# Windowed attention with a convolution: where the scores, Q and V live, and who takes the root

## What was changed

VectorE gets windows 0 to 3 and GpSimd 4 to 7, where they alternated. ScalarE writes V transposed into a tile of its own, and Q of VectorE's windows into PSUM (`QP`). The scores (`SP`) and the summed product (`AP`) live in PSUM, with a copy of GpSimd's scores in SBUF (`SG`). The banks for projections become three, where there were four and four more. VectorE and GpSimd wait for the whole front ("l"), no longer for Q, K and V alone. The convolution's addition moves behind the next "qk". In the tail the weights and bias are centred once, the bias is added by a matmul, ScalarE squares from PSUM and takes a square root, and VectorE takes the reciprocal with one correction step, where GpSimd raised to the power -1/2.

```diff
+    OWN = 4
-    Q = [k.alloc([8, 8, 24]) for _ in range(3)]
+    Q = [k.alloc([8, 8, 16]) for _ in range(3)]
+    VT = [k.alloc([8, 8, 8]) for _ in range(3)]
...
-    R, R4, RB = k.banks(0, 4), k.banks(4, 1, 4), k.banks(0, 4, 2)
+    R, RB = k.banks(0, 3), k.banks(0, 4, 2)
+    AP = k.bank(3)[:, 0, :]
+    SP = [k.bank(4 + j)[:, 0, :].rearrange("p (w i j) -> p w i j", w=8, i=8) for j in range(2)]
+    QP = [k.bank(6 + j)[:, 0, 0:64 * OWN].rearrange("p (w i c) -> p w i c", w=OWN, i=8) for j in range(2)]
...
                 yield "qk", n
+            if n >= 2:
+                yield "lepe", n - 2
...
# TensorE, front of groups 8 to 15
-                r = R4.take("q", n, by=((act, "q", n),))
-                for il in range(8):
-                    t = k.mm(r[:, il // 2, 192 * (il % 2):192 * (il % 2) + 192], col(il), BD[:, 1, 0:192], True, True)
...
+                for i2 in range(4):
+                    r = R.take("q", n, i2, by=((act, "qkv", n, i2),))
+                    for j in range(2):
+                        t = k.mm(r[:, 192 * j:192 * j + 192], col(2 * i2 + j), BD[:, 1, 0:192], True, True)
+                    t.then_inc(*pe.done("q", n, i2))
                 r = R.take("l", n, by=((act, "l", n),))
...
# TensorE, tail
-                    k.mm(o, YT2[:, h, c0:c1:4], BP[:, 1, :], False, True)
+                    k.mm(o, YT2[:, h, c0:c1:4], BP[:, 1, :], False, False)
+                    k.mm(o, ONE[0:1], LB[0:1, 0, 256 * h:256 * h + 256], False, True)
...
# ScalarE, front of groups 8 to 15
+                for i2 in range(4):
+                    act.wait_ge(pe, "q", n, i2)
+                    for j in range(2):
+                        i = 2 * i2 + j
+                        qkv = R.of("q", n, i2)[:, 192 * j:192 * j + 192].rearrange("p (w c) -> p w c", c=24)
+                        nc.scalar.activation(q[:, :, i, :], qkv[:, :, 0:16], ACT.Copy).then_inc(*act.done("qk", n))
+                        nc.scalar.activation(qp[:, :, i, :], qkv[:, 0:OWN, 0:8], ACT.Copy).then_inc(*act.done("q", n))
+                        nc.scalar.activation(vt[:, :, :, i], qkv[:, :, 16:24], ACT.Copy).then_inc(*act.done("v", n))
+                    act.also("qkv", n, i2)
...
             elif what == "soft":
                 act.wait_ge(dve, "centred", n)
-                nc.scalar.activation(sf, sf, ACT.Exp, scale=SCL).then_inc(*act.done("e", n))
+                act.wait_ge(pool, "av", n - 2)
+                nc.scalar.activation(SP[n % 2], SP[n % 2], ACT.Exp, scale=SCL).then_inc(*act.done("exp", n))
+                act.wait_ge(act, "exp", n)
+                nc.scalar.activation(SG[n % 2], SP[n % 2][:, OWN:8], ACT.Copy).then_inc(*act.done("e", n))
...
# VectorE
             if what == "qk":
-                dve.wait_ge(act, "q", n)
+                dve.wait_ge(act, "l", n)
...
-                for w in range(1, 8, 2):
-                    nc.vector.tensor_tensor(pv[:, w], q[:, w, :, 0:8].unsqueeze(2).to_broadcast([P, 8, 8, 8]),
+                for w in range(OWN):
+                    nc.vector.tensor_tensor(pv[:, w], QP[n % 2][:, w].unsqueeze(2).to_broadcast([P, 8, 8, 8]),
...
-                    nc.vector.tensor_tensor(pv[:, w], S[n % 2][:, w].unsqueeze(2).to_broadcast([P, 8, 8, 8]),
-                                            q[:, w, :, 16:24].rearrange("p j c -> p c j").unsqueeze(1).to_broadcast([P, 8, 8, 8]),
-                                            ALU.mult).then_inc(*dve.done("av", n))
+                    nc.vector.tensor_tensor(pv[:, w], SP[n % 2][:, w].unsqueeze(2).to_broadcast([P, 8, 8, 8]),
+                                            VT[n % 3][:, w].unsqueeze(1).to_broadcast([P, 8, 8, 8]), ALU.mult).then_inc(*dve.done("av", n))
...
# GpSimd's products change in the same way, with SG for S; in its tail:
-                nc.gpsimd.tensor_tensor(m[:, 3, :], m[:, 2, :], k.nhalf, ALU.pow).then_inc(*pool.done("yrstd", rl))
+                nc.gpsimd.tensor_tensor(y, y, LB[:, 2, :], ALU.add).then_inc(*pool.done("yb", rl))
# ScalarE, tail
+                nc.scalar.activation(sm[rl % 4][:, 1, :], sm[rl % 4][:, 0, :], ACT.Sqrt).then_inc(*act.done("ystd", rl))
```

More of the change, by code:

```diff
@@ L1106, in l1_attn @@
     mark = k.off
-    Q = [k.alloc([8, 8, 24]) for _ in range(3)]
+    Q = [k.alloc([8, 8, 16]) for _ in range(3)]
+    VT = [k.alloc([8, 8, 8]) for _ in range(3)]
     PR = [k.alloc([4096]) for _ in range(2)]
-    S, AA = ([k.alloc([8, 8, 8]) for _ in range(2)] for _ in range(2))
+    SG, AA = [k.alloc([8 - OWN, 8, 8]) for _ in range(2)], [k.alloc([8, 8, 8]) for _ in range(2)]
     A2 = [k.alloc([8, 16, 8]) for _ in range(2)]
@@ L1112, in l1_attn @@
     mz = [k.alloc([3, 64]) for _ in range(2)]
+    assert k.off <= k.W
     k.off = mark
@@ L1196, in col @@
                     return XT[:, c, group(sset, il) * P:group(sset, il) * P + P]
-                r = R4.take("q", n, by=((act, "q", n),))
-                for il in range(8):
-                    t = k.mm(r[:, il // 2, 192 * (il % 2):192 * (il % 2) + 192], col(il), BD[:, 1, 0:192], True, True)
-                    if il % 2:
-                        t.then_inc(*pe.done("q", n, il // 2))
+                for i2 in range(4):
[3 more added lines that the diff above has]
+                    t.then_inc(*pe.done("q", n, i2))
                 r = R.take("l", n, by=((act, "l", n),))
@@ L1227, in tensor @@
         pe.wait_ge(act, "yt", NJ - 1, 1)
-        pe.wait_ge(dma, "bp")
+        pe.wait_ge(dve, "attn", NJ - 1)
+        pe.wait_ge(dve, "centred weights")
         for s, rl in skew(16, LAGS):
@@ L1251, in scalar @@
                 act.wait_ge(pool, "a2", n - 3)
+                if n >= 2:
+                    act.wait_ge(dve, "qk", n - 2)
+                vt, qp = VT[n % 3], QP[n % 2]
                 if n < 8:
@@ L1255, in scalar @@
                             act.wait_ge(pe, "q", n, t2, c2)
-                            w0 = 4 * t2 + 2 * c2
+                            w = slice(4 * t2 + 2 * c2, 4 * t2 + 2 * c2 + 2)
                             v = R.of("q", n, t2, c2).rearrange("p (w n) -> p w n", w=2)
[L1258 to L1261, removed]
+                            qkv = v[:, :, 0:192].rearrange("p w (i c) -> p w i c", c=24)
@@ new lines, in scalar @@
+                            nc.scalar.activation(q[:, w], qkv[:, :, :, 0:16], ACT.Copy).then_inc(*act.done("qk", n))
+                            if w.stop <= OWN:
+                                nc.scalar.activation(qp[:, w], qkv[:, :, :, 0:8], ACT.Copy).then_inc(*act.done("q", n))
+                            nc.scalar.activation(vt[:, w].rearrange("p w c j -> p w j c"), qkv[:, :, :, 16:24], ACT.Copy).then_inc(
+                                *act.done("v", n))
+                            nc.scalar.activation(le[:, w].rearrange("p w i c -> p w (i c)"), v[:, :, 192:256], ACT.Copy).then_inc(
+                                *act.done("l", n, t2, c2))
@@ L1273, in scalar @@
                 act.wait_ge(dve, "centred", n)
-                sf = S[n % 2].rearrange("p w i j -> p (w i) j")
-                nc.scalar.activation(sf, sf, ACT.Exp, scale=SCL).then_inc(*act.done("e", n))
+                act.wait_ge(pool, "av", n - 2)
+                nc.scalar.activation(SP[n % 2], SP[n % 2], ACT.Exp, scale=SCL).then_inc(*act.done("exp", n))
+                act.wait_ge(act, "exp", n)
+                nc.scalar.activation(SG[n % 2], SP[n % 2][:, OWN:8], ACT.Copy).then_inc(*act.done("e", n))
             elif what == "back" and n < 8:
@@ L1290, in scalar @@
             if s == 0:
-                act.wait_ge(dve, "yc", rl)
-                act.wait_ge(dve, "tn", rl - 4)
-                nc.scalar.activation(Z[rl % 4], Y[rl % 4], ACT.Square).then_inc(*act.done("ysq", rl))
+                act.wait_ge(pe, "r", rl)
+                act.wait_ge(dve, "yss", rl - 4)
+                nc.scalar.activation(Z[rl % 4], RB.of("r", rl)[:, 0, :], ACT.Square).then_inc(*act.done("ysq", rl))
+            elif s == 1:
+                act.wait_ge(dve, "yvar", rl)
+                act.wait_ge(dve, "yn", rl - 4)
+                nc.scalar.activation(sm[rl % 4][:, 1, :], sm[rl % 4][:, 0, :], ACT.Sqrt).then_inc(*act.done("ystd", rl))
     def xcol(copy, i, **kw):
@@ L1319, in vector @@
         nc.vector.tensor_tensor(l0[:, 0:7], l0[:, 0:7], BD1[:, 0:7], ALU.add).then_inc(*dve.done("consts"))
+        dve.wait_ge(dma, "bp")
+        dve.wait_ge(dma, "lb")
+        for w, name in ((BP.rearrange("p b (x c) -> p (b x) c", c=16), "weights"), (LB[:, 0, :].rearrange("p (x c) -> p x c", c=16), "bias")):
+            mean = mz[0].rearrange("p a b -> p (a b)")[:, 0:32]
+            dve.settle()
+            nc.vector.tensor_reduce(mean, w, AX.X, ALU.add).then_inc(*dve.done())
+            dve.settle()
+            nc.vector.tensor_scalar(mean, mean, 1.0 / 16, None, ALU.mult).then_inc(*dve.done())
+            dve.settle()
+            nc.vector.tensor_tensor(w, w, mean.unsqueeze(2).to_broadcast([P, 32, 16]), ALU.subtract).then_inc(
```

(67 more changed lines are left out.)

## The program it belongs to

```python
def _branch(q, k, v, cw, cb, H_sp, W_sp, Hg, Wg):
    scale = hd ** (-0.5)                      # hd = 8
    ...
    lepe = lax.conv_general_dilated(vimg, cw, (1, 1), [(1, 1), (1, 1)], ...)   # per channel
    lepe = lepe + cb[None, :, None, None]
    ...
    attn = jax.nn.softmax(part(q) * scale @ jnp.swapaxes(part(k), -1, -2), axis=-1)
    out = attn @ vw + lepe
...
qkv = (tok @ qkv_w).reshape(B, -1, 3, C)
x1 = _branch(q[..., :h], k[..., :h], v[..., :h], conv_w0, conv_b0, 1, SPLIT, Hg, Wg)
x2 = _branch(q[..., h:], k[..., h:], v[..., h:], conv_w1, conv_b1, SPLIT, 1, Hg, Wg)
att = jnp.concatenate([x1, x2], axis=-1) @ proj_w + proj_b
mu = att.mean(-1, keepdims=True)
var = ((att - mu) ** 2).mean(-1, keepdims=True)
normed = (att - mu) * lax.rsqrt(var + EPS) * ln_w + ln_b
tok = tok + normed
```

## The kernel as it stood

| | before |
|---|---|
| time, median of 3 (range) | 5605.07 us (5598.99 to 5613.82) |
| time of the profiled execution | 5610.99 us |
| its span | 5609.8 us |
| from one group's Exp to the next, early and late groups | 27.7 us |
| one step of the tail | 7.89 us |
| VectorE busy from 1725 to 1930 us | 204.03 of 205.00 us |
| GpSimd busy in the same stretch | 139.87 us |
| TensorE busy in it, granted clock | 122.38 us, 0.53 of full |

### One profiled run, no edit

The page is one execution under the profiler, slowest core; times in us unless marked ns, Lnnn a source line. Parts: engine busy times, 40 slices in busy tenths (PEclk is TensorE's granted clock), DMA queues, the critical chain, the costliest instruction groups (busy, mean ns, idle before and its releaser), DMA issues. The chain is left out here.

```text
span 5609.8 us, 65661 instructions
## 1 busy us (share of the span) xinstructions
PE 4543.3 (81%) x23080; PEld 2446.9 (44%) x23080; DVE 3249.2 (58%) x5548; ACT 1619.9 (29%) x3040; POOL 1853.4 (33%) x1796
## 2 busy tenths in 40 slices
PE   7996889899965654268799988876999998797687
PEld 5772222344433543145433333333555554343465
DVE  5866777677739996688545556653333332455532
ACT  1113666311111110256422222221111111354332
POOL 1223221001116667345301111355555554111411
PEclk9997999999985556689999999887999999898698
DMA  4320000100000000310001111015999987101000
GB/s 141 94 72 8 2 2 2 72 1 0 0 10 0 0 0 0 84 59 1 27 25 30 56 31 43 16 39 140 233 238 237 217 210 164 35 1 42 2 1 30
DMA packets 156613, 331.83 MB, mean 59 GB/s; under 512 B 26017, under 2 KB 39841, under 8 KB 154722
## 3 DMA queue, kind: packets, MB, share of 16 engines
q1 hardware_dynamic: 109314, 227.07, 13.1%
q0 software_dynamic: 46976, 100.56, 9.0%
HBM read 377.88 MB, written 79.30 MB: 81 GB/s over the span
## 5 line engine op out<-in xcount | busy, mean ns | idle before, releaser
L204 PE MATMUL ps<-arena 128*128 128x512 f32 (+17 forms) x18760 | 3979.4, 452 | 629.9 <-DMA arena<-in_L_gamma 83.4
L204 PEld LDWEIGHTS ps<-arena 128*128 128x128 f32 (+6 forms) x18760 | 1910.7, 167 | 2497.6 <-issue 1299.5
L209 PE MATMUL ps<-arena 128*128 128x128 f32 (+2 forms) x3296 | 436.9, 273 | 384.5 <-DVE arena L265 79.2
L209 PEld LDWEIGHTS ps<-arena 128*128 128x128 f32 (+2 forms) x3296 | 356.9, 141 | 564.0 <-issue 302.5
L255 POOL TENSOR_SCALAR arena<-arena 128x1 f32<-128x1 f32 x192 | 67.6, 352 | 1125.1 <-DVE arena L249 1123.5
L2789 POOL DMA_INDIRECT moe_y<-arena x191 | 305.6, 1600 | 305.5 <-DVE arena L2758 230.6
L866 DVE TENSOR_REDUCE arena<-ps 128x2 f32<-128x1024 f32 x256 | 303.9, 1219 | 86.2 <-PE ps L204 85.5
L2354 DVE TENSOR_REDUCE arena<-ps 128x2 f32<-128x256 f32 (+3 forms) x256 | 199.0, 820 | 258.3 <-PE ps L204 258.3
L2741 DVE SCALAR_TENSOR_TENSOR arena<-ps,arena 128x128 f32<-128x128 f32 x382 | 103.7, 313 | 409.7 <-ACT arena L2728 409.7
L2328 ACT ACTIVATE arena<-ps 128x1024 f32<-128x1024 f32 (+3 forms) x256 | 166.2, 701 | 577.7 <-PE ps L204 577.7
L2396 POOL TENSOR_SCALAR_AFFINE_SELECT arena<-arena 128x512 f32<-128x512 f32 x128 | 82.0, 641 | 709.1 <-ACT arena L2328 708.9
(11 more groups left out here) (297 smaller groups left out, 4363.7 us busy)
## 6 DMA issues: line engine op xcount, KB each, us to landing
arena<-in_L_ffn_gu SPq DMA_DIRECT2D x191, 768.0 KB
arena<-in_L_ffn_dn SPq DMA_DIRECT2D x191, 256.0 KB
arena<-in_L_ffn_dn SPq DMA_DIRECT2D x191, 128.0 KB, 4.1
arena<-in_L_ffn_w SPq DMA_DIRECT2D x64, 256.0 KB, 2.8
moe_y<-arena SPq DMA_DIRECT2D x34, 256.0 KB
arena<-in_L_ffn_w_gate SPq DMA_DIRECT2D x32, 256.0 KB, 6.8
arena<-in_L_ffn_w_up SPq DMA_DIRECT2D x32, 256.0 KB, 3.5
arena<-in_L_ffn_w_down SPq DMA_DIRECT2D x32, 256.0 KB, 2.8
```

The costliest lines, as they stand in the source:

```text
L204: return self.nc.tensor.matmul(out, lhsT, rhs, start=start, stop=stop, skip_group_check=True)
L209: return self.nc.tensor.transpose(out, in_, ident[0:n, 0:n])
```

## A guess before measuring

The prediction took VectorE to bound the first level's attention stage, at 27.7 us a group before the change. Its terms, 62 - 12 + 61 - 5 = 106 us gained, led to 5500 us, range 5455 to 5555.

## Timing with the edit

Change in run time: -1.5%.

The changed kernel takes 5515.92 us (median of 3, 5513.35 to 5536.1) against 5605.07 us, 89 us less. The ratio of the means is 0.985, with a 95% interval of 0.9808 to 0.9891. The profiled execution's span is 5514.7 us.

A forecast was written before the change was run, and what follows sets the result against it.

The forecast's parts named there:

- Products priced by the collision alone: First level's attention: VectorE's eight products at 0.7 us each beside GpSimd's, 5.6 us a group for 15.9 us.
- Early groups: First eight attention groups: about 20 us each instead of 27.7 us, 8 x 7.7 = 62 us gained.
- the 2.5 us put on top: First eight groups: VectorE's 17.5 us becomes about 20 us, as the fourth projection waits for a copy behind the Exp.
- Late groups: Last eight groups: VectorE also waits for the copy of the convolution's matmuls; 29 us a group, 12 us lost.
- 13.3 in the sum: Last eight groups: the convolution's term, 13.3 us, in the sum of 29 us a group.
- Tail: Tail's 16 steps: without GpSimd's power in a 7.9 us loop, 16 x 3.8 = 61 us gained.
- the bound by VectorE's 3.5 us of work and TensorE's 4: Tail step without GpSimd's power: VectorE has 3.5 us of work and TensorE, with the bias matmuls, about 4.
- Centring the weights: Tail's weights, centred ahead: costs 5 us.

## Review

### Why the prediction's total held, and which of its steps did not

The kernel takes 5515.92 us; 5500 us was predicted, in a range of 5455 to 5555. The main cause is the one that was named: VectorE's products have one input in PSUM and no longer collide with GpSimd's. With both inputs in SBUF again and everything else left as changed, the kernel took 5629.04 us, 113 us more, and more than the 5605.07 us of before; VectorE's four products with K went from 2.5 to 5.7 us and GpSimd's from 4.9 to 6.7 us. Two inputs in SBUF alone don't explain it, as such an addition took 0.69 us with GpSimd idle. The Trainium skill states this in SBUF — State Buffer, Who interferes with whom: a VectorE instruction with two SBUF inputs contends with a GpSimd instruction that reads SBUF, and one with at most one, outside its two-port modes, doesn't; the traces agree, by these numbers. The Trainium skill's SBUF — State Buffer, Terms, has the loser of the shared ports blocked for the whole of the other's instruction. The measurement differs: undisturbed, a pass takes 0.62 us on VectorE (with one input in PSUM) and 1.23 us on GpSimd, so that taking turns would make it 1.85 us on both, yet colliding, VectorE's took 1.42 us (5.68 for four) and GpSimd's 1.69 us (6.74 for four): both were slowed, and on average neither waited the other's pass out.

- **Products priced by the collision alone.** The prediction put all of the fall of VectorE's eight products from 15.9 to 5.6 us a group down to it; they take 5.0. Part belongs to the layout of V: with V read across, eight elements apart, and the operand still in PSUM, VectorE's product with V took 1066 ns where it takes 680, and a group grew by 1.2 us. And with both inputs in SBUF, but V contiguous and the windows split as changed, the four products with V took 6.74 us, not the 10.19 of before; the layout and the split weren't tried apart there.
- **Early groups, 20 us expected, 62 us gained.** They take 17.3 us, and the part up to the Exp of group 7 gained 71.6 us. VectorE's own work was priced nearly rightly, at 17.5 us; the step that failed is the 2.5 us put on top, for projections that rotate through three banks and wait for copies behind the Exp. VectorE waits 0.22 us for the last of those copies, and its own work bounds the group.
- **Late groups, 29 us expected, 12 us lost.** The wait was read rightly: the convolution's matmuls, formerly hidden, stand between the Exp and the next products, which wait for their copy. With the products waiting for Q, K and V alone the kernel took 5426.05 us and a late group 18.0 us. The size was off: 30.96 us a group, 26.2 us lost. The convolution was priced at the 13.07 us of before (13.3 in the sum), and it takes 15.72 us, because TensorE's granted clock stays at half where it had been full for part of the block. The sum itself slips too: 29 us against 27.7 is 1.3 us a group, 10 us in all, where 12 were written.
- **Tail, about 4 us a step expected, 61 us gained.** It takes 5.3 us, and the tail gained 40.0 us. The step that failed is the bound by VectorE's 3.5 us of work and TensorE's 4: a chain through both engines was left out. VectorE's scaling, GpSimd's gain and bias (1.27 us each), VectorE's addition and the root's correction lead to the next scaling, since that addition is placed ahead of the next step's root. With the bias left out, a step took 4.19 us and TensorE bounded it. That the fall from 7.89 us comes of the power on GpSimd is read from the trace, where VectorE waited 2.69 us a step for it; no run took it out alone.
- **Centring the weights, 5 us expected.** It costs nothing in the end: VectorE copies its first tokens at 1658.04 us instead of 1657.36, then waits for TensorE ahead of every later copy (0.89 to 1.10 us), and the first product starts 1.2 us earlier than before.
- **Not foreseen:** after the last group's Exp its remaining products, also shorter, gain 5.6 us.

The early groups gained more and the late ones and the tail less than expected. Errors of 10, 14 and 21 us nearly cancel with the smaller ones, so that 89 us measured stand against 105: that the total came so near is luck in part.

### What to carry to other kernels

Where VectorE and GpSimd multiply side by side from SBUF, moving one of VectorE's operands to PSUM can be worth much, 113 us here; undo that operand alone to see it. After such a move, look at what each consumer really waits for: here the ring of banks, cut to three, cost little, while a wait for one copy too many cost 90 us, as much as the whole change gained. Price a loop of two engines by walking its semaphores once around, not by the work of its busier engine.

### What the runs showed of the hardware that was not expected

Twice much the same work of TensorE ran at another granted clock. In the kernel before, a full clock was granted within the convolution's block; in the kernel after it stayed at 0.50 until the convolution was over, though in both the work begins after idle time (7 to 11 us before, 9 to 10 us after) and runs on without a gap. What ran ahead of the convolution differs: 16 projection matmuls before, 4 after. In the tail of the changed kernel the clock was 0.50 for the first 16 us, 0.96 for the next 8 and 0.89 over the 60 after them; with only the wait for the convolution moved, the same tail was granted 0.50 for the first 24 us and 0.53 over the 60 after them, in all of which TensorE never paused, and a step took 7.1 instead of 5.3 us. What decides this wasn't tried.

VectorE's small scaling of the variances (128 x 32) took 0.18 us alone and 0.76 us when it began beside a GpSimd product, ending with that product. The Trainium skill's SBUF — State Buffer, Who interferes with whom, names tensor_scalar among the operations that can take the port pair shared with GpSimd; the trace agrees, as it was back at 0.18 us in the run where GpSimd had finished by then.
